# Constant matmuls in TensorE's waits, divided TensorE pieces and new turns in a two-stream decoder

**Profiler page.** One profiled execution on the slowest core, in us unless ns is written; L12 is line 12 of the kernel. 1 busy time (PEld: TensorE's weight loads), 2 busy tenths in 40 slices (PEclk: granted clock), 3 DMA queues, 4 the chain that ended last, 5 costly groups with the idle time before them and its releaser, 6 DMA issues.

```text
span 591.7 us, 7468 instructions
## 1 busy us (share of the span) xinstructions
PE 380.8 (64%) x2724; PEld 264.5 (45%) x2730; DVE 393.3 (66%) x1081; ACT 240.0 (41%) x504; POOL 86.3 (15%) x90
## 2 busy tenths in 40 slices
PE   0792989786647778722476969898663667871323
PEld 0571978544314454411344848765431435431111
DVE  0559893347686675377989784434768757547797
ACT  0630471243663324563621337214365332456621
POOL 4310001101001111021323300001101010112131
PEclk9967896799955599775577879978985769987555
DMA  8130000000000010000000000000000000000000
GB/s 327 59 125 1 2 0 2 1 1 1 0 2 1 1 32 1 1 0 0 1 1 35 1 1 1 1 1 1 0 2 1 1 1 1 1 1 1 0 0 37
DMA packets 5508, 9.53 MB, mean 16 GB/s; under 512 B 1248, under 2 KB 2784, under 8 KB 5344
## 3 DMA queue, kind: packets, MB, share of 16 engines
q1 hardware_dynamic: 5472, 9.06, 4.3%
HBM read 8.01 MB, written 1.05 MB: 15 GB/s over the span
## 4 chain that ended last, share of the span: by engine, by line
PE 42%; DVE 38%; ACT 11%; issue 4%; POOL 2%; DMA 1%; SPq 1%; POOLq 0%; ACTq 0%; DVEq 0%
DVE xmax L1350 5%; PE bank L702 3%; PE bank L712 3%; PE bank L567 3%; PE bank L723 3%; PE bank L667 3%; PE bank L620 3%; DVE XB L1495 3%; PE bank L759 2%; DVE work L1492 2%; PE bank L592 2%; DVE stats L1177 2%; ACT work L994 2%; PE bank L726 2%; POOL rstd L1107 2%
## 5 line engine op out<-in xcount | busy, mean ns | idle before, releaser
L1107 POOL TENSOR_TENSOR rstd<-var_e,minus_half 128x4 f32<-128x4 f32 x24 | 24.8, 1033 | 369.7 <-DVE var_e L1187 369.7
L1350 DVE TENSOR_REDUCE xmax<-bank 128x16 f32<-128x1024 f32 x32 | 37.7, 1218 | 43.0 <-PE bank L715 42.8
L994 ACT ACTIVATE work<-bank 128x1024 f32<-128x1024 f32 x32 | 31.0, 1019 | 24.6 <-PE bank L726 24.6
L901 ACT ACTIVATE X_odd<-Y,shift,rstd 128x128 f32<-128x128 f32 x24 | 10.5, 485 | 51.1 <-DVE shift L1191 51.1
L723 PE MATMUL bank<-work,xK 32*128 32x256 f32 x256 | 20.1, 431 | 14.9 <-DVE work L1357 7.7
L844 PE MATMUL bank<-C,XB 128*128 128x128 f32 x16 | 5.0, 409 | 33.6 <-DVE XB L1495 33.6
L1177 DVE BATCH_NORM_STATS2 stats<-Y 128x6 f32<-128x128 f32 x96 | 23.4, 283 | 2.8 <-PE bank L652 2.0
L901 ACT ACTIVATE X_even<-Y,shift,rstd 128x128 f32<-128x128 f32 x24 | 10.5, 486 | 34.4 <-DVE shift L1191 34.4
L1144 POOL TENSOR_TENSOR work<-work 128x1024 f32<-128x1024 f32 x8 | 19.1, 2391 | 29.9 <-DVE work L1487 19.8
L712 PE MATMUL bank<-xK,work 32*128 32x128 f32 x512 | 18.8, 283 | 6.1 <-DVE xmax L1350 3.3
L702 PE MATMUL bank<-XT,W 128*128 128x512 f32 x32 | 21.9, 821 | 1.0 <-ACT XT L892 1.0
(11 more groups left out here) (247 smaller groups left out, 1078.5 us busy)
## 6 DMA issues: line engine op xcount, KB each, us to landing
RD<-in_rounds SPq DMA_DIRECT2D x8, 256.0 KB, 4.5
FFW<-in_weights SPq DMA_DIRECT2D x1, 1280.0 KB, 7.8
MT<-in_mask_t SPq DMA_DIRECT2D x4, 256.0 KB, 4.7
out<-X_even SPq DMA_DIRECT2D x4, 256.0 KB, 2.2
W<-in_weights SPq DMA_DIRECT2D x1, 768.0 KB, 9.3
W<-in_weights SPq DMA_DIRECT2D x1, 512.0 KB, 5.0
RD<-in_rounds SPq DMA_DIRECT2D x4, 128.0 KB, 4.2
M<-in_mask SPq DMA_DIRECT2D x4, 128.0 KB, 4.5
```

The lines of the kernel that those rows point to most:

```text
L901: fn(s.X[n + 1][:, t, :], s.Y[:, t, :], ACT.Identity, bias=s.shift[:, t:t + 1], scale=s.rstd[:, t:t + 1]).then_inc(t_.x[n].sem, 1)
L994: fn(s.PT[:, b, 2 * g:2 * g + 2, :], s.bank[:, 2 * g:2 * g + 2, :], ACT.Exp, scale=SCALE).then_inc(x.exp.sem, 1)
L1107: pool.tensor_tensor(s.rstd[:, :], s.var_e[:, :], minus_half[:, :], ALU.pow).then_inc(t_.rs[n].sem, 1)
L1350: red(s.xmax[:, b, :, 2 * g:2 * g + 2, 16:18].rearrange("p m j i -> p j m i"), s.bank[:, 2 * g:2 * g + 2, :].rearrange("p j (m i n) -> p j ...
```

**Timings so far.**

- median of 3 runs: 595.27 us (590.15 to 596.76)
- the profiled execution's own time: 593.49 us
- its span: 591.7 us
- mean granted TensorE clock: 0.776
- TensorE matmuls busy: 380.8 us (64%) in 2724
- VectorE busy: 393.3 us (66%)
- ScalarE busy: 240.0 us (41%)
- GpSimd busy: 86.3 us (15%)

**Computes.**

```python
x = _layernorm(x + _L0_attn_ref(x, ...))        # 16 heads; only the 35 queries that rank highest on sampled keys attend
x = _layernorm(x + _L0_xattn_ref(x, ctx, ctx, mask, ...))   # cross attention to 64 keys, q, k and v by one weight
x = _layernorm(x + _L0_ffn_ref(x, ...))         # silu(gate) * up, then down; activations rounded to 8 bits, ternary weights
x = _layernorm(x + _L1_attn_ref(x, ...))        # a linear recurrence with complex decay
x = _layernorm(x + _L1_xattn_ref(x, ctx, ctx, mask, ...))
x = _layernorm(x + _L1_ffn_ref(x, ...))         # linear 128 to 512, convolution over 3 tokens, silu, linear 512 to 128
```

**Modification.**

`TURNS["tensor"]` gets two more letters: a and b call `warm` for stream 0 and stream 1. `warm` multiplies a bf16 identity by itself into columns of one PSUM bank of the stream that hold nothing at that time; each stream's `idle` names the bank and the first column, and every call writes 512 columns in all (one matmul of 512, or four of 128 where `idle` is `(3, 384)`). Nothing reads what it writes. The new string of TensorE holds 964 characters, of them 221 a and 198 b, against 505 before; one call more stands fixed in the new `conv` piece of each of the four rounds. More yields divide the projections, the ranking and score matmuls and the output matmuls; some yields right behind another are taken out. The rows of turns of all engines are new. The diff, with the strings and repeated forms cut:

```diff
@@ -52,31 +52,35 @@
 TURNS = {
     "tensor": (
...
+        "ba0aa00000100110000101a1a211bbabb1a10a1a1a0001b0b00b000000000b0b000000100011000100100000101101111100101000100101101aa001"
...
+        "bbab"
...
@@ -418,7 +424,10 @@
             for way in ways:
                 next(way, None)
             for n in TURNS[name]:
-                next(ways[int(n)], None)
+                if n in "ab":
+                    warm(streams["ab".index(n)])
+                else:
+                    next(ways[int(n)], None)
             assert all(next(way, "end") == "end" for way in ways), name
...
@@ -488,10 +497,19 @@
         def _(pe):
             mm, tr = pe.matmul, pe.transpose
+            def warm(s):
+                b, low = s.idle
+                n = 512 - low
+                for _ in range(512 // n):
+                    mm(s.bank[:, b, low:512].rearrange("p (k n) -> p k n", n=P), ident_bf[:, :], ident_bf[:, :].unsqueeze(1).broadcast_to([P, n // P, P]), start=True, stop=True)
             def x_transposes(s, h, n):
...
@@ -519,13 +539,17 @@
                     yield
                     pe.wait_ge(t_.ctc[n].sem, t_.ctc[n].by(b + 1))
                     out_tiles(s, h, n, b, [s.CT[:, t, :] for t in (2 * b, 2 * b + 1)], [wt(w)] * 2)
+                s.idle = (0, 0)
             def attention(s):
                 yield "project"
+                s.idle = None
                 pe.wait_ge(s.cross[0].kc.sem, s.cross[0].kc.by(2))
                 pe.wait_ge(s.cross[0].vc.sem, s.cross[0].vc.by(2))
                 mm(s.bank[:, 0, :], wt("a_q"), s.XT0, start=True, stop=True).then_inc(s.a_proj.sem, 1)
+                yield
                 mm(s.bank[:, 1, :], wt("a_k"), s.XT0, start=True, stop=True).then_inc(s.a_proj.sem, 1)
+                yield
                 for t in range(NT):
                     last = mm(s.tiles_of(3)[:, t, :], s.XT0[:, t * P:(t + 1) * P], wt("a_v"), start=True, stop=True)
                 last.then_inc(s.a_proj.sem, 1)
...
@@ -572,6 +599,7 @@
                 for k in range(2):
                     last = tr(s.bank[0:64, 0, k * P:(k + 1) * P], s.meas[:, k, :], ident)
                 last.then_inc(s.a_mt.sem, 1)
+                s.idle = (2, 0)
                 yield "slots"
                 pe.wait_ge(s.a_slot.sem, s.a_slot.by(4))
                 for k in range(2):
@@ -580,11 +608,13 @@
                 yield "gather"
...
@@ -696,9 +728,12 @@
                 x = s.cross[h]
                 yield from x_transposes(s, h, n - 1)
                 yield f"query{h}"
+                s.idle = (2, 0) if h == 0 else None
                 pe.wait_ge(s.tails.xtc[n - 1].sem, s.tails.xtc[n - 1].by(1))
                 pe.wait_ge(x.kc.sem, x.kc.by(1))
                 for a in range(2):
+                    if a:
+                        yield
                     mm(s.bank[:, a, :], wt(f"x{h}_q")[:, a * P:(a + 1) * P], s.XT[:, :], start=True, stop=True).then_inc(x.q.sem, 1)
                 def strip(j):
@@ -706,11 +741,14 @@
                 def rank(b):
                     for u in range(2):
+                        if u:
+                            yield
                         for a in range(2):
                             for j in range(4):
                                 o = (2 * u + a) * P
                                 mm(s.bank[:, j, o:o + P], s.xQ[strip(j), a, (2 * b + u) * P:(2 * b + u + 1) * P],
...
                     for j in range(4):
                         last = mm(s.bank[:, j, :].rearrange("p (u m n) -> p u m n", u=2, m=4), ident_bf[:, :],
                                   s.mbias[:, 2 * b:2 * b + 2, :].unsqueeze(2).broadcast_to([P, 2, 4, SC]), start=False, stop=True)
...
@@ -758,14 +800,18 @@
                         for j in range(4):
                             last = mm(s.bank[32 * j:32 * j + 32, b, a * S:(a + 1) * S], s.xV[:, b, 4 * a + j, :], s.PT[:, b, j, a * S:(a + 1) * S], start=True, stop=True)
                     last.then_inc(x.pv.sem, 1)
+                s.idle = (2, 0)
                 yield f"unturn{h}"
                 for b in range(NB):
-                    yield
+                    if b:
+                        yield
...
@@ -829,16 +880,24 @@
                 last.then_inc(s.g_bc.sem, 1)
                 yield from quant_transposes(s, 1)
                 yield "inner"
+                s.idle = None
                 pe.wait_ge(s.quant[1].tc.sem, s.quant[1].tc.by(1))
                 pe.wait_ge(s.g_bcc.sem, s.g_bcc.by(1))
                 for b in range(NB):
+                    if b:
+                        yield
                     for c in range(FC):
                         last = mm(s.bank[:, 2 * b + c // 2, (c % 2) * S:(c % 2 + 1) * S], tern[:, 3, c * P:(c + 1) * P],
                                   s.xqT[:, 2 * b:2 * b + 2, :], start=True, stop=True)
                     last.then_inc(s.g_h.sem, 1)
+                yield "conv"
+                pe.wait_ge(s.g_hc.sem, s.g_hc.by(NB))
+                s.idle = (3, 0)
+                warm(s)
                 yield "peak"
                 for b in range(NB):
-                    yield
+                    if b:
+                        yield
                     pe.wait_ge(s.g_ab.sem, s.g_ab.by(b + 1))
                     for k in range(2):
                         last = tr(s.bank[:, b, k * P:(k + 1) * P], s.h2abs[:, b, k * P:(k + 1) * P], ident)
...
@@ -852,13 +911,18 @@
                     last.then_inc(s.g_bt.sem, 1)
                 yield "out5"
                 for b in range(NB):
-                    yield
+                    if b:
+                        yield
+                    s.idle = None
                     pe.wait_ge(s.g_q.sem, s.g_q.by(b + 1))
                     for k in range(2):
+                        if k:
+                            yield
                         for c in range(FC):
                             last = mm(s.tiles_of(out_bank(5, b))[:, 2 * b + k, :], s.h2q[:, b, c, k * P:(k + 1) * P], tern[:, 4, c * P:(c + 1) * P],
                                       start=(c == 0), stop=(c == FC - 1))
                     last.then_inc(s.tails.o[5].sem, 1)
+                s.idle = (0, 0)
             def whole_round(s):
                 yield from keys(s, 0)
...
@@ -1198,11 +1262,12 @@
             def add_and_normalise(s, h, n, res, tag=None):
                 t_ = s.tails
                 yield f"sum{n}"
-                if tag:
-                    dve.wait_ge(tag.sem, tag.by(1))
                 for b in range(2):
                     c = slice(2 * b, 2 * b + 2)
-                    yield
+                    if b:
+                        yield
+                    elif tag:
+                        dve.wait_ge(tag.sem, tag.by(1))
                     dve.wait_ge(t_.o[n].sem, t_.o[n].by(b + 1))
                     tt(s.Y[:, c, :], s.tiles_of(out_bank(n, b))[:, c, :], res[:, c, :], ALU.add).then_inc(t_.y[n].sem, 2)
...
```

More of the change, by code:

```diff
@@ L54 @@
     "tensor": (
[L55 to L58, removed]
@@ L59 @@
-        "0001000111110101101000000"
+        "ba0aa00000100110000101a1a211bbabb1a10a1a1a0001b0b00b000000000b0b000000100011000100100000101101111100101000100101101aa001"
+        "110011001000101100001111111a100ba0bab1ba10b110111aa000111000aa1011011010001111a11110100ab0aabaabbaa0aaaaba11bb10b0b00100"
+        "010001b1b101ab0011b100b01b0b01a1b010a0b10000baaababbbabaababbabaab1bab100a1ba0b010bbabbbaabbba1aabaababababbabaabbab0aaa"
+        "bbbabbabbbbaa0ba0101a01100100110a1110000000a10000101111110abab110000101011010000b0b00b0000b000110b0010000100000000aa1aa1"
@@ new lines @@
+        "bab0abaaba0ba11010aa1a0100111b00010ba00110011010010010b0000111aa1a1bbbbbabaaa0abb00aababaaab1a0bbabab1a111101100011a1101"
+        "0a100111a01a1110010a10111a11a110a000111010111b100010001b10001110a111001b11001100101010101000101a11a1bbabbaaabbabbaababaa"
+        "a00aa1ba1010b0b1bbabbabaababba1ba1aa11baaa1a1ba1aa1bbaba1b1aa01baba1aba1ab0aaabbaaa0bab0b1b1b1b0b1bbaababaab1babababaabb"
+        "a01100111111110a1bbaa11111111a1b1a111a1abbaabbabbababbaaababaaaaa11aba111abbabbab1bba111bb1aa1a1a11abaababbbaabbabbaabaa"
@@ L60 @@
+        "bbab"
     ),
     "scalar": (
[L62 to L65, removed]
+        "000200012110111010000000000000000100100000000010011100101011001111011100101110001001010011101101000111010111000000001100"
@@ L66 @@
+        "101011111101000111001100001101111101010100011010010001011010000001111110001000001111101101011010000001000001000010010000"
+        "010111000100000010100110001010010000100001100110011001110101001101011011011111101010011110001010011110010111000101010110"
+        "001110101010110110011011101111111111111111111111111111111111111011"
     ),
     "gpsimd": (
-        "010110012110101001110010011010110010010100110101100111000110101010010"
+        "000101011021001011000010001100001011011010101101010101001001111101111"
@@ L69 @@
     ),
     "vector": (
[L71 to L78, removed]
@@ L79 @@
```

(36 more changed lines are left out.)

**Estimate beforehand.** The prediction took a mixed chain, 42% TensorE and 38% VectorE, to set the end. Clock -34 us, calls on the path +16 and pieces and turns -2 gave -20 us: 575 us, within 548 to 604.

**Effect.** The kernel now needs 5.9% less time.

The changed kernel takes 559.76 us (median of 4 runs, 557.38 to 560.77), the kernel before beside it 595.54 us: 35.8 us less, a ratio of 0.941 with a 95% interval of 0.9345 to 0.9475. The prediction was 575 us, within 548 to 604.

What follows compares the result with a forecast made beforehand.

Steps and rivals of the forecast that it cites:

- the granted clock of TensorE: TensorE's part of the chain, 249 us: mean granted clock from 0.776 to about 0.90 shortens it by 34 us.
- The calls' price: 423 constant matmuls in TensorE's waits cost about 110 us; one in seven running past its wait puts 16 us on the path.
- The term that was mis-sized: Divided pieces and new turns: 2 us of gain, from offsetting the streams more, though the last stretch is one stream alone.
- The feared end: Stream 1 nearly alone for a third of a round: 25 us, plus 37 us of calls, 623 us; slower's chance 0.25.

**Why the prediction was nearly right, and which term was mis-sized.**

**The main cause is the granted clock of TensorE, held up by the constant matmuls.** Forecast was that 110 us of these calls in TensorE's idle time would raise the mean granted clock from 0.776 to about 0.90 and shorten TensorE's part of the chain by 34 us. The clock rose to 0.930 and the kernel's own TensorE work on the chain of dependent work that ended last fell from 249 to 214 us, by 35. With the calls taken out of the changed kernel and all else kept, it took 586.1 us at 0.787: 26 us of the 36 are gone. With the calls put into the old order alone, the old kernel took 577.2 us at 0.925, 16 us less than without. With every second call it took 574.9 us at 0.857, with calls of a quarter of the columns 581.0 us at 0.818. On a line of time against clock from no calls to all calls of the changed kernel, the two doses between them lie within 2 us.

The chip's side of it is seen in one wait: after 16.6 us without work TensorE was granted half of its clock and two transposes took 0.69 us; with the wait filled they took 0.44 us. The Trainium skill, "TensorE: Matmul & The Clock Gate", section "Part 1: The HAM clock gate", says that the throttled state is the default and that activity releases it; the traces agree, with 0.50 between 266 and 286 us before and 0.85 or more after, in every window of 50 us and in the last one of 58 us.

**The calls' price was about right.** Forecast were 110 us in all and 16 us of it on the path. The calls are busy for 121.8 us, overlaps counted once (107.7 in the 371 matmuls of 512 columns, 0.29 us each, and 20.1 in the 208 of 128 columns), and hold 3.6% of the chain, 20 us. Of these, 5.4 us are the last 25 calls, for which nothing waits, so about 14 us can have held up work. The last piece of the chain (start, duration, what):

```profile
551.40 5.40 PE bank L505 x25
```

The Trainium skill, "TensorE: Matmul & The Clock Gate", section "Single matmul latency", gives (398 + N) / 2.4 ns at the full clock, 379 ns for 512 columns; the median of the calls here is 379 ns, so this trace agrees, with the reserve that the profile models the ends of matmuls. What a call adds in a row of calls is less: 21 of them took 5.29 us, 0.25 us each.

**The term that was mis-sized is that of the order, and with it the gain of the calls in the new order.** The divided pieces and new turns were priced at 2 us of gain. Without any calls they measured 7 us (586.1 against 593.1 us), and with the clock held up on both sides 17 us (559.8 against 577.2 us, though the calls stand at other places in the two). The calls were priced at 34 - 16 = 18 us of gain. They measured 16 us in the old order (593.1 to 577.2 us) and 26 us in the new one (586.1 to 559.8 us). So 575 us was too slow in two ways that can't be parted cleanly: counted with the order first, the order brought 5 us more than forecast and the calls 8 us more; counted with the calls first, the calls came in near their price and the order brought 15 us more. The 35 and 20 us read from the chain match the two forecasts of 34 and 16, but they compare two kernels that differ in order as well, and their difference of 15 us is less than the calls measured in either order; they support the mechanism and are no full account of the gain. The division of pieces has little part in it: with the pieces whole and the rows of turns kept, the kernel took 562.8 us.

Where the rows gain is read from two places. First, the start: before, TensorE's first matmul waits for stream 1's data, which is loaded after stream 0's:

```profile
14.00 1.19 PE L688 MATMUL bank<-RD,W 128*128 128x128 f32 x4 [14.00 <-DMA RD<-in_rounds]
```

The new row begins with stream 0:

```profile
9.45 1.03 PE L505 MATMUL bank<-ident_bf 128*128 128x512 bf16 x2 [9.45 <-DVEq L1676]
10.28 1.06 PE L720 MATMUL bank<-RD,W 128*128 128x128 f32 x4
```

That is 3.7 us earlier (14.00 to 10.28) for the first real matmul. Second, VectorE's wait for the ranking scores, its largest before. Below it is shown before, in the old order with calls, in the new order without calls, and in the changed kernel:

```profile
DVE xmax L1350 <- PE bank L715: 42.8, 12, 9.9
DVE xmax L1392 <- PE bank L741: 34.9, 12, 7.6
DVE xmax L1410 <- PE bank L749: 22.0, 10, 7.2
DVE xmax L1414 <- PE bank L753: 19.4, 9, 5.8
```

The new order alone took 20.8 us off this wait (42.8 to 22.0), and the calls alone 7.9 us (42.8 to 34.9). So it shrank mostly by the order and less by the clock. VectorE's wait for the sums of the softmax (`xden`) grew a little, from 23.6 to 24.9 us.

The two effects don't simply add up: 7 us for the order alone and 16 us for the calls alone are 23 us, and together they measured 33 (593.1 to 559.8 us). In the old order 0.149 of clock brought 16 us, in the new one 0.143 brought 26 us. The calls stand at other places in the two orders, so that an order as such makes the clock worth more isn't shown.

**The feared end came, but shorter, and did not make the kernel slower.** Forecast as the way to a slower kernel was that stream 1 runs nearly alone for about a third of a round at the end, with 25 us more from that and 37 us of calls on the path. A third is what the row of turns gives by count: four of TensorE's last 45 real turns are stream 0's. In the changed kernel's trace TensorE's last matmuls for stream 0 end at 501 us (first line of the two below, TensorE's and the store queue's timeline):

```profile
500.77 0.39 PE L922 MATMUL bank<-tern,work 128*128 128x128 bf16 x4
...
539.20 16.38 SPq L457 DMA_DIRECT2D out<-X_even  x2
```

From there to the end, 57 of the 558 us, TensorE works for stream 1 alone, the calls aside. That is about a fifth of the 279 us that a round takes with two rounds of a stream in the span, where a third would be 93 us. VectorE still has the last normalisation of stream 0 to do and finishes it at 539 us, so the stores of the two streams are issued 16 us apart (second line); before, both were issued within 0.8 us at 588.5. VectorE was not full in this stretch: it was busy for 35.34 of the last 58 us, at a granted clock of 0.85. No run changed the end alone, so what it costs isn't known. One wait in it lasts 8.8 us, and the transposes behind it take 0.69 us again, as at half clock before; between 542 and 550 us the granted clock was 0.51.

```profile
542.28 0.69 PE L903 MATMUL bank<-C,XB 128*128 128x128 f32 x2 [8.83 <-DVE XB L1560]
```

**What stays open.**

How the gain of the rows divides between the earlier start, the distance between the streams and the smaller waits of VectorE was not isolated; no run changed one of them alone. Why the calls brought 26 us in the new order and 16 in the old is open too. Whether calls at other places in the old order would reach under 577 us wasn't tried either.

**What to carry to other kernels.**

Where TensorE is on the chain for a large share and idles in long waits, multiply its time on the chain by one less the ratio of the granted clocks before and after (the one after is an estimate until it is measured): 249 us x (1 - 0.776/0.930) is 41 us here. This leaves out what the calls themselves cost: measured with that cost, they brought 16 us in the old order and 26 us in the new one. Half of the calls gave 11 us, all of them 26, so up to this number more filling paid; more calls were not tried. A new order was worth 7 us without the calls and 17 us with them, so the two are best measured together and each alone, not priced one by one.

**What the runs showed of the hardware that wasn't expected.**

Calls cut short did little for the clock: 423 calls of 128 columns raised the mean granted clock from 0.787 to 0.818 while TensorE's busy time went from 384.6 us to 410.2 us of a span of about 580; about half of the calls in full raised it to 0.857 with 426.1 us busy. A call of 512 columns cost 0.25 us within a row of 21, but a single one took 379 ns to its end (the median); between 542 and 550 us, at a granted clock of 0.51, the median was 634 ns.
